# Reordering TensorE's and ScalarE's work at three seams of an attention and FFN layer

## The edit

Four orders are changed; the arithmetic stays the same.

1. The wait for all copies of attention output no longer stands ahead of the score block. The first projection of each chunk waits for seven copies, and its last matmul for the eighth.
2. In chunk 0 TensorE computes three of the four column blocks of score block 4, then the transposes of tile 3, then the fourth column block. VectorE copies the transposes ahead of the row maximum of tile 4.
3. For tile 15 the last two of four square sums move behind the gelus of groups 0 and 1; the square sums of the residual of tiles 14 and 15 move two groups later. VectorE's small work on tiles 14 and 15 is moved by one to three groups.
4. ScalarE gets a gelu of one column ahead of the first FFN gelu, which loads the gelu table there.

```diff
-                def scores(t, side, banks):
+                def scores(t, side, banks, last=True):
...
-                    i.then_inc(s_S.h, 1)
+                    if last:
+                        i.then_inc(s_S.h, 1)
...
                     acc_free(r)
+
+                    if t % 4 == 0 and cq == 0:
+                        tn.wait_ge(s_ave.h, 8 * (t // 4) + 7)
                     for dt in range(8):
+                        if t % 4 == 0 and cq == 0 and dt == 7:
+                            tn.wait_ge(s_ave.h, 8 * (t // 4) + 8)
                         i = tn.matmul(bank_ps(r)[:],
...
                 for cn in range(1, 5):
-                    if cn < 4:
-                        scores(4 * cn, 0, (2, 3, 0, 1) if cn == 1 else (0, 1, 2, 3))
                     if cn == 1:
+
+                        scores(4, 0, (2, 3, 0), last=False)
                         tr(3, 0, ps_a[4])
                         tr(3, 1, ps_a[5])
+                        scores(4, 0, (1,))
+                    elif cn < 4:
+                        scores(4 * cn, 0, (0, 1, 2, 3))
...
                         av(cn - 1, d)
-                    tn.wait_ge(s_ave.h, 8 * cn)
                     if cn == 1:
                         tn.wait_ge(s_wo.h, 128)
...
                         if 1 <= t < 15:
                             sq_x(t - 1)
-                        sq_a(t, (2, 3))
+                        if t < 15:
+                            sq_a(t, (2, 3))
+
+                s.activation(gelu_in[:], cst[:, 0:1], AF.Gelu)
...
                     gelu(gg, 1)
-                    if gg < 8:
-                        sq_x_quarter(14 + gg // 4, gg % 4)
+                    if gg < 2:
+                        sq_a(15, (2 + gg,))
+                    elif gg < 10:
+                        sq_x_quarter(14 + (gg - 2) // 4, (gg - 2) % 4)
...
                     b = 4 * (cn - 1)
-                    if cn < 4:
-                        smax(4 * cn)
                     if cn == 1:
                         t_out(3, 0, ps_a[4])
                         t_out(3, 1, ps_a[5])
+                    if cn < 4:
+                        smax(4 * cn)
...
-                    if gg == 0:
+                    if gg == 1:
                         small_a(15)
-                    if gg == 1:
+                    if gg == 2:
                         attn_norm(15)
-                    if gg == 2:
+                    if gg == 3:
                         x1_half(15, 0)
                         x1_half(15, 1)
-                    if gg == 4:
+                    if gg == 7:
                         small_x(14)
-                    if gg == 5:
+                    if gg == 8:
                         nmr_3(14)
-                    if gg == 9:
+                    if gg == 11:
                         small_x(15)
-                    if gg == 10:
+                    if gg == 12:
                         nmr_3(15)
```

More of the change, by code:

```diff
@@ L155, in build_program @@
     at[0] = at_p
+    gelu_in = small("gelu_in", [128, 1])
     mv4 = small("mv4", [128, 2, 2])
```

## What the kernel has to compute

```python
def _layernorm(x, axis=-1, eps=1e-5): ...
def _L0_attn_ref(x, Wqkv, bqkv, Wo, bo):          # x: 8 x 2048 x 4096, d = 1024, one head
    qkv = jnp.einsum('bsc,cf->bsf', x, Wqkv) + bqkv
    ...
    attn = jnp.einsum('bqd,bkd->bqk', q, k) * scale
    attn = jax.nn.softmax(attn, axis=-1)
    out = jnp.einsum('bqk,bkd->bqd', attn, v)
    return jnp.einsum('bqd,dc->bqc', out, Wo) + bo
def _L0_ffn_ref(x, up, down, perm):               # 16 blocks of 256 channels, hidden 1024 each
    ...
    t = jnp.einsum('bhd,hdm->bhm', t, up)
    t = jax.nn.gelu(t, approximate=False)
    t = jnp.einsum('bhm,hmd->bhd', t, down)
    ...
x = x + _layernorm(_L0_attn_ref(_layernorm(x), Wqkv, bqkv, Wo, bo))
x = x + _layernorm(_L0_ffn_ref(_layernorm(x), up, down, perm))
```

## Where the time went without the edit

| what | before |
|---|---|
| median of 3 runs | 1682.96 us (1680.85 to 1683.12) |
| the profiled execution | 1679.47 us |
| its span on the slowest core (core 3) | 1677.9 us |
| spans of the cores | 1672.4 to 1677.9 us, core 0: 1677.8 us |
| TensorE matmul busy | 1606.6 us, 96% |
| VectorE busy | 624.2 us, 37% |
| ScalarE busy | 616.5 us, 37% |
| mean granted TensorE clock, by core | 0.982 to 0.991 |

### Its profile

The page is one execution under the profiler, slowest core; times in us unless marked ns, Lnnn a source line. Parts: engine busy times, 40 slices in busy tenths (PEclk is TensorE's granted clock), DMA queues, the critical chain, the costliest instruction groups (busy, mean ns, idle before and its releaser), DMA issues.

```text
span 1677.9 us, 28671 instructions; the slowest of 8 cores (1672.4 to 1677.9 us)
## 1 busy us (share of the span) xinstructions
PE 1606.6 (96%) x11296; PEld 1090.9 (65%) x11296; DVE 624.2 (37%) x1134; ACT 616.5 (37%) x729; POOL 175.1 (10%) x317
## 2 busy tenths in 40 slices
PE   2799999999999999999999999999899999999995
PEld 2469954888886444444444444444488888888884
DVE  6456400000000000004163470654555566656655
ACT  3234410000000000102244352443577767776775
POOL 4112000000000000000000010110101112111210
PEclk7899999999999999999999999999999999999998
DMA  9997196445775965684133461587896877577745
GB/s 141 162 151 112 25 166 106 72 63 82 114 105 79 135 90 95 137 151 76 32 75 96 88 150 46 126 198 191 179 336 178 193 182 203 178 197 169 213 135 205
DMA packets 168147, 227.87 MB, mean 136 GB/s; under 512 B 116048, under 2 KB 130256, under 8 KB 155728
## 3 DMA queue, kind: packets, MB, share of 16 engines
q0 software_dynamic: 35296, 145.77, 44.5%
q1 hardware_dynamic: 132720, 80.28, 19.7%
HBM read 229.15 MB, written 75.50 MB: 182 GB/s over the span
## 4 chain that ended last, share of the span: by engine, by line
PE 92%; DVE 3%; DMA 3%; issue 1%; ACT 0%; POOL 0%; DVEq 0%; POOLq 0%; ACTq 0%
PE ps_g L586 27%; PE ps_f L770 13%; PE ps_m L756 13%; PE ps_g L629 13%; PE ps_p L703 10%; PE ps_p L695 7%; PE ps_s L666 7%; DMA x_scr<-u 2%; PE ps_t L574 1%; DVE bnst L968 1%; DMA xb<-x 1%; DMA u<-x 1%; DVE obl L1197 0%; DVE xb L988 0%; DVE pb L1043 0%
## 5 line engine op out<-in xcount | busy, mean ns | idle before, releaser
L586 PE MATMUL ps_g<-h1T,ws 128*128 128x512 bf16 (+1 forms) x2528 | 449.3, 341 | 2.0 <-DVE h1T L995 2.0
L586 PEld LDWEIGHTS ps_g<-h1T,ws 128*128 128x128 bf16 x2528 | 248.3, 98 | 199.7 <-issue 4.7
L924 ACT ACTIVATE midT<-ps_m 128x1024 bf16<-128x1024 f32 x256 | 248.3, 1020 | 117.1 <-PE ps_m L756 116.6
L756 PE MATMUL ps_m<-h2T,ud_sb 128*128 128x256 bf16 x2048 | 246.1, 274 | 3.5 <-ACT midT L924 3.5
L770 PE MATMUL ps_f<-ud_sb,midT 128*128 128x256 bf16 x2048 | 245.3, 273 | 0.0
L703 PE MATMUL ps_p<-wo_sb,oT 128*128 128x512 bf16 x1024 | 223.0, 379 | 2.2 <-DVE pb L1043 1.2
L629 PE MATMUL ps_g<-wv,h1T 128*128 128x256 bf16 x2048 | 223.7, 273 | 0.0
L756 PEld LDWEIGHTS ps_m<-h2T,ud_sb 128*128 128x128 bf16 x2048 | 200.9, 98 | 28.0 <-issue 3.8
L770 PEld LDWEIGHTS ps_f<-ud_sb,midT 128*128 128x128 bf16 x2048 | 200.9, 98 | 23.8
L629 PEld LDWEIGHTS ps_g<-wv,h1T 128*128 128x128 bf16 x2048 | 200.4, 98 | 23.4
L1015 DVE TENSOR_REDUCE negmax<-ps_s 128x1 f32<-128x2048 f32 x16 | 36.7, 2292 | 390.2 <-PE ps_s L666 390.2
(11 more groups left out here) (75 smaller groups left out, 968.7 us busy)
## 6 DMA issues: line engine op xcount, KB each, us to landing
out<-ob POOLq DMA_DIRECT2D x56, 512.0 KB, 4.6
xb<-x POOLq DMA_DIRECT2D x64, 256.0 KB, 15.2
u<-x POOLq DMA_DIRECT2D x16, 1024.0 KB, 11.4
x_scr<-u POOLq DMA_DIRECT2D x16, 1024.0 KB, 7.4
xf<-x_scr SPq DMA_DIRECT2D x16, 1024.0 KB, 8.1
ud_sb<-ud_scr SPq DMA_DIRECT2D x16, 1024.0 KB, 26.1
xq<-x_scr POOLq DMA_DIRECT2D x56, 256.0 KB, 5.9
ws<-wq POOLq DMA_DIRECT2D x8, 1024.0 KB, 34.7
```

The costliest lines, as they stand in the source:

```text
L586: i = tn.matmul(ps_g[n % 4][:, 0:width], ws[w][:, ct, :], h1T[cn][:, ct, lo:lo + width], start=(ct == 0), stop=(ct == CT - 1))
L756: i = tn.matmul(ps_m[h][:, mi, :], up_sb[gi][:, kt, mt, :], h2T[:, 2 * gi + kt, :], start=(kt == 0), stop=(kt == 1))
L924: s.activation(midT[gg % 2][:, 4 * h:4 * h + 4, :], ps_m[h][:], AF.Gelu).then_inc(s_gel.h, 1)
```

## Expected

TensorE, busy for nearly the whole span, was taken to bound the kernel. Attention terms of 9.4 us plus 1 us at the gelus made 10.4 us, so 1672.5 us, range 1667.5 to 1676.5.

## On the chip

New time over old: 0.9939, so faster.

| what | before | after |
|---|---|---|
| median | 1680.76 us (6 runs) | 1673.61 us (6 runs) |
| ratio of undisturbed runs | | 0.9939, 95% interval 0.9926 to 0.9952 |
| span of the slowest core | 1677.9 us (core 3) | 1670.5 us (core 0) |
| spans of the cores | 1672.4 to 1677.9 us | 1656.8 to 1670.5 us |

The ratio puts the gain at 10.3 us of 1680.76 (8.1 to 12.4).

The account below looks back on a forecast made before the run.

Parts of the forecast that it names:

- the seams of attention: TensorE's idle times around the attention chunks: removing them and the lower clock behind chunk 0 was to save 9.4 us.
- the gelu seam: FFN opening: 3.5 us waiting for first gelus plus 2.0 us of lower clock; 1 us of 5.5 counted.
- Scores ahead of the copies: Three score blocks behind attention output: scores no longer wait for its copies but run over them, saving 3.4 us.
- the split wait: Last chunk's first projection: seven matmuls run over the last copy of attention output, saving 0.9 us.
- the clock's 1.6: Behind chunk 0's idle time the granted clock was 0.60 over 4 us; removing that was to save 1.6 us.
- Chunk 0's early transposes: Chunk 0: transposes ahead of a quarter of the score block, copies ahead of the row maximum, saving 3.5 us.
- its wait for weights at 1243.78 on core 0: FFN: core 0 is released there by weights loaded only after the last projection; TensorE would arrive earlier and wait.
- weights that do not hold TensorE back: FFN opening: the case where the whole gelu seam counts, giving about 1668 us.
- The feared way to slower: FFN: tile 15's residual a group later delays weights, stalling TensorE up to some 14 us, about 1688 us; slower 0.02.

## Afterwards

### Why the prediction was right

**The main cause.** The kernel became 10.3 us faster (ratio 0.9939, 0.9926 to 0.9952; 1672.5 us had been forecast, from a median of 1682.96 before in three runs, and 1673.61 us was the median), mostly because TensorE no longer idles at the seams of attention. With the attention seams alone changed the kernel was 8.2 us faster (ratio 0.9951, 0.9937 to 0.9964); with the gelu seam alone, where the first FFN gelus come sooner, it gained nothing that can be measured (0.9995, 0.9980 to 1.0009). The forecast gain was 10.4 us: 9.4 in attention and 1 at the gelus. That the sum came out within 0.1 us is luck: the attention part gave about 1 us less and the gelu part, on top of it, about 1 us more (10.3 less 8.2), and both differences are within the noise.

**Scores ahead of the copies (forecast 3.4 us), the split wait (0.9 us).** TensorE waited for the copies of attention output ahead of three score blocks, and at the last chunk's first projection. Both waits are gone from the trace. The stage from the first attention output to the first up matmul fell from 414.8 to 409.4 us, mean of eight cores, 5.4 us. Forecast for it was 5.9: these 4.3 and the clock's 1.6 below.

**Chunk 0's early transposes (forecast 3.5 us and 1.6 us of clock).** From the first score to the first attention output the time fell from 41.8 to 38.1 us, 3.7 us on every core. The granted clock behind it, 0.60 over 4 us before on the slowest core, is 1.00 after on the slowest core, and TensorE gets 20 matmuls done in that window instead of 12. Together the attention seams gave 9.1 us in the profiled executions; 9.4 was forecast.

**A part was given back at the end of the projections.** TensorE's waits there for VectorE's copies out of PSUM rose from 0.7 to 1.6 us, mean of eight cores (1.5 with the attention seams alone changed, 0.9 with the gelu seam alone), and to 4.4 us on core 3. There VectorE waits for the residual input. The chain of waits of that core after the change goes through the store of one residual tile, which must leave its buffer, and the load of the next:

```profile
1166.16 12.26 DMA x_scr<-u
...
1179.01 12.99 DMA u<-x
```

The prediction did not have this term. The same store and load took 12.67 and 11.21 us on that core before: the transfers do not get faster when TensorE does.

**The gelu seam (forecast 1 us of a possible 5.5).** Before, TensorE idled 2.8 to 3.5 us behind its first up matmuls, until ScalarE had done two square sums, loaded the gelu table and made the first gelus. The prediction counted only 1 us of this, because TensorE would reach the FFN's weights earlier and wait there; the 1 us itself was judged, not worked out.

This was the step that carried the risk, and it held: the idle time at the gelus fell to 0.5 us on every core, and on cores 0, 3, 4 and 7 a wait of 2.45 to 4.52 us for weight block 6 came 20 us later. The prediction read its wait for weights at 1243.78 on core 0, which was for block 10 and 0.44 us long; the one that grew was that for block 6, so the mechanism was right and the block another.

The loads of blocks 6 to 13 can be issued only when the last projection has read the weights that lie in the same memory, and on these cores block 6 lands some 22 us after: on core 0 of the new kernel the chain has 22.94 us from the issue, and TensorE waits 4.5 us; with the gelu seam alone it was 22.01 us, and 3.42 us of wait on the slowest core. The last projection is not the only thing that holds the loads back. Two loads of residual tiles stand ahead of them in the SyncE queue and wait for the transposes of the second tile: on core 0 these landed at 1195.61, the last projection was over at 1195.56, and block 6's load went out at 1196.77. On cores 0, 1, 4, 6 and 7 it went out 0.5 to 1.2 us behind the last projection, on cores 2, 3 and 5 only 0.1 us. The time from the last projection to group 6 is thus set by the queue and the transfer on the late cores, and getting there earlier only moves the wait.

This is shown by taking the late weights away: with those loads left out the whole change was 15.8 us faster than before (0.9906, 0.9888 to 0.9925), the FFN took 467.6 to 468.7 us on every core, and the same kernel without the gelu part took 4.7 us longer in that stage. So the seam's own size was judged fairly (5.5 forecast, 4.7 by the stage), and the weights took most of it back on the late cores. For weights that do not hold TensorE back the prediction had about 1668 us, a gain of 14.9; measured were the 15.8.

**What was finer than forecast.** The prediction spoke of core 0; the rest do not behave alike. After the change the FFN took 468.0 us on core 2, which waits for no weights, and 475.1 us on core 0, more than the 473.0 us before: a wait of 4.5 us, with a lower clock behind it, costs more than the gelu wait of 3.5 us at full clock and 1.5 us of waits for weights had on that core. The gelu seam helped the cores whose weights came in time and not those whose weights came late, and the metric is the slowest core. What sets the late cores apart is the transfer: in the 20 us from the issue of block 6's load the SyncE queue moved 2.8 to 3.0 MB on cores 0, 3, 4 and 7 and 3.9 to 4.1 MB on cores 1, 2, 5 and 6. Core 0 from 1196.77 and core 2 from 1189.05 (packets, MB, share of the window):

```profile
q1 hardware_dynamic: 368, 2.75, 41.1%
...
q1 hardware_dynamic: 546, 4.08, 57.2%
```

The profiles of the kernel before and of the one with the gelu seam alone split in the same way, with cores 0, 3, 5 and 6 as the late ones (3.0 to 3.3 MB against 4.0 to 4.5), and in all three the late cores are the four whose load goes out last. Why, is open. Mean spans fell by 11.3 us, from 1675.2 to 1663.9, the slowest by 7.4, from 1677.9 to 1670.5.

**The feared way to slower.** Tile 15's residual comes a group later, with the last two weight blocks behind it, and up to some 14 us had been feared. It cost no wait: no core waited for blocks 14 or 15. The two waits of 0.4 and 0.5 us on core 4 and the one of 0.5 us on core 3 behind block 6 are for blocks 12 and 13.

**Two queues, one set of DMA engines.** The Trainium skill says in "DMA: Bandwidth & Descriptors", section "Issuing engines are not separate DMA queues", that transfers started by different engines run on the same 16 DMA engines and interleave. The trace agrees: in the FFN opening before the change (core 3, 1195 to 1265 us) both the SyncE queue's loads (q1) and GpSimd's stores and loads (q0) are under way, and their shares of the DMA engines' time add up to 98.6%; the columns are packets, MB and share of the window.

```profile
q1 hardware_dynamic: 9320, 14.47, 72.4%
q0 software_dynamic: 697, 5.05, 26.2%
```

Not tried: whether block 6 lands earlier with the two residual loads that stand ahead of it in the queue put behind it.

### What to carry to other kernels

Before counting an idle time at a seam as gain, look past it (here 20 us) for the next thing that is set by a transfer whose start does not move with the seam: a weight buffer that becomes free only when the stage before it ends sets a floor for the opening of the next stage. A wait that ended on another engine's copy, with nothing timed by a transfer close behind it, paid about in full here, and where the granted clock was below 1.00 behind it, it paid more than its length. When all cores run one program, read the seam on each core: the slowest decides, and here it was one whose transfers were late.

### What the runs showed of the hardware

The length of TensorE's idle time did not by itself tell whether the clock falls to its lower level of 1.2 GHz. In the kernel before, core 0 idled 3.53 us in chunk 0 and 3.53 us at the gelus, with matmuls right before both. Its windows behind the first and the second:

```profile
789.00:793.00 4.00, 4.00 (x13) 1.51 (x12) 0.16 (x1) 0.27 (x2) 0.00 (x0) 0.64 0.01 4
...
1210.00:1214.00 4.00, 3.72 (x34) 3.27 (x35) 0.00 (x0) 4.00 (x7) 0.00 (x0) 1.00 1.02 195
```

In the kernel after, behind a wait of 2.77 us for weights on core 4:

```profile
1216.00:1220.00 4.00, 3.52 (x19) 2.64 (x20) 0.00 (x0) 1.22 (x2) 0.00 (x0) 0.62 0.97 320
```

and behind one of 2.45 us on core 3:

```profile
1218.00:1222.00 4.00, 3.62 (x34) 3.27 (x35) 0.00 (x0) 2.43 (x3) 0.00 (x0) 1.00 0.99 297
```

Nor is there a length between these two that parts them: with the gelu seam alone changed core 0 waited 2.46 us for weights and core 6 2.51 us, and the windows behind are

```profile
1226.00:1230.00 4.00, 3.62 (x18) 2.64 (x19) 0.00 (x0) 1.02 (x1) 0.00 (x0) 0.57 0.96 311
...
1227.00:1231.00 4.00, 3.44 (x32) 3.13 (x33) 0.00 (x0) 2.26 (x3) 0.00 (x0) 1.00 0.95 295
```

Where the clock fell, the next 32 matmuls (16 up of group 6, 16 down of group 5) took 6.4 us instead of 3.5 on core 0 of the kernel after (from 1220.00 to 1226.40), 2.9 us on top of the wait. It may be part of why cores that run the same program differ by a few us; no run tests that.

The Trainium skill gives in "ScalarE: Activation LUTs", section "What ACT_TABLE_LOAD costs", about 1.28 us for the load and 1.38 us of drain with it. The load took 1.28 us in the traces before and after; the drain was not seen: on core 3 of the kernel before, ScalarE's last instruction ahead of the load ends at 1207.62, the load begins at 1207.63, and the first gelu starts at 1208.93, 1.30 us later. In the kernel after the load stands ahead of the first up matmuls (core 0: at 1192.24, with 0.20 us for the gelu of one column behind it), and ScalarE still waits 2.91 us for TensorE behind them.
